# Nine chunks of one unit fetched row by row through SyncE's queue in both attention passes, with GpSimd's gathers of them left out

### What is the reference?

```python
def _gat(x, src, dst, W, att_src, att_dst, bias, n):
    xw = (x @ W).reshape(n, H, D)
    a_src = jnp.einsum('nhc,hc->nh', xw, att_src)
    a_dst = jnp.einsum('nhc,hc->nh', xw, att_dst)
    logits = jax.nn.leaky_relu(a_src[src] + a_dst[dst], NEG_SLOPE)
    m = jax.ops.segment_max(logits, dst, num_segments=n)
    ex = jnp.exp(logits - m[dst])
    s = jax.ops.segment_sum(ex, dst, num_segments=n)
    alpha = ex / (s[dst] + EPS)
    out = jax.ops.segment_sum(xw[src] * alpha[..., None], dst, num_segments=n)
    return out.mean(axis=1) + bias
...
h = jax.nn.relu(_gat(x, src, dst, W1, att_src1, att_dst1, b1, n) + (x @ lW1 + lb1))
out = _gat(h, src, dst, W2, att_src2, att_dst2, b2, n) + (h @ lW2 + lb2)
...
x = _layernorm(x + layers_1_and_2(x), axis=-1)
# third layer: ef = concat(x[src], x[dst]); att = relu(ef @ W_lin.T + b_lin);
# alpha = edge softmax of att over dst; segment_sum(alpha * ef, dst) @ W_out.T + b_out
x = _layernorm(x + layer_3(x), axis=-1)
```

### What does the change do?

For passes 0 and 1, the first nine chunks of unit 123 get a place of their own beside the ring (`side_rows`). In pass 0 SyncE loads their 1152 source indices once. In both passes SyncE's loop becomes two loops of nine turns of six units; behind the store and the own-row load of each unit of these loops (units 6 to 113), SyncE loads ten or eleven indices into registers and issues as many DMAs of one row each (71 floats) from the table into that place, 1152 in a pass. GpSimd issues three gathers for unit 123 instead of twelve. ScalarE waits for the 1152 rows ahead of that unit, copies its logits in two pieces, and TensorE reads the nine chunks from the new place; the counts on the gathers' semaphores are lowered to match. Semaphores that were done with are used again, with new names.

```diff
+    SIDE, SIDES, SIDE_W = NU - 8, 9, 71
+    SIDE_LOOPS = 2
+    SIDE_TURNS = (NU - RING) // RING // SIDE_LOOPS - (1 if SIDE_LOOPS == 2 else 0)
+    SIDE_STEP = SIDES * P // (SIDE_LOOPS * SIDE_TURNS)
+    assert SIDE_LOOPS * SIDE_TURNS * SIDE_STEP == SIDES * P and P % SIDE_STEP == 0 and GW <= SIDE_W <= HALF
+    assert SIDES <= 2 * G and SIDE_TURNS * SIDE_STEP <= G * D
...
+    def came_aside(p, c, count):
+
+        return sum(count(min(SIDES - G * i, G)) for before in range(2) for i in range(-(-SIDES // G))
+                   if (SIDE + i) % RING == c.s and (before < p or before == p and c.at_least(SIDE + i)))
+
     def first_landed(p, c):
 
-        return landed(p, c, 1, 1, 2, 2)
+        return landed(p, c, 1, 1, 2, 2) - 16 * came_aside(p, c, lambda m: 1)
 
     def rest_landed(p, c):
 
-        return landed(p, c, G - 1, LASTC - 1, G - 2, LASTC - 2)
+        return landed(p, c, G - 1, LASTC - 1, G - 2, LASTC - 2) - 16 * came_aside(p, c, lambda m: m - 1)
...
+        side_room = sb_over_x("side_room", [P, SIDES * HALF])
+        sb_over_x("rest_of_x", [P, 1520 - SIDES * HALF])
...
+        side_rows = side_room[:, :].rearrange("p (c w) -> p c w", w=HALF)
+        side_src = logit3[0:SIDE_LOOPS, :, :].rearrange("p c d -> p (c d)").bitcast(I32)[:, 0:SIDE_TURNS * SIDE_STEP]
+        side_in, side_before = (src0_aside0_in, src_aside1_in), (16, 48)
+
+        def beside(c):
+
+            return min(max(SIDES - G * (c.u - SIDE), 0), G) if c.at_least(SIDE) else 0
+
+        def chunk_rows(c, j):
+            if j < beside(c):
+                return side_rows[:, G * (c.u - SIDE) + j, :]
+            return rows_g[:, G * c.s + j, :]
...
+            def fetch_side_rows(p, c, h):
+
+                if SIDE_STEP == P:
+                    k, r0 = c.q - 1, 0
+                else:
+                    k, r0 = c.q - 1 - SIDE_TURNS * h, SIDE_STEP * h
+                t0, t1 = [SIDE_STEP * (c.s + i) // RING for i in range(2)]
+                at = SIDE_STEP * (c.q - 1 - SIDE_TURNS * h)
+                _, nodes = nc.values_load_multi_w_load_instructions(side_src[h:h + 1, bass.ds(at + t0, t1 - t0)],
+                                                                    engines=(mybir.EngineType.SP,))
+                for t, node in zip(range(t0, t1), nodes):
+                    r = r0 + t
+                    sp.dma_start(side_rows[r:r + 1, bass.ds(k, 1), 0:SIDE_W].rearrange("p a w -> p (a w)"),
+                                 tab[p][bass.ds(node, 1), HALF:HALF + SIDE_W]).then_inc(side_in[p], 16)
+
+            def units_aside():
+
+                for u in range(RING):
+                    yield unit(u), None
+                for h in range(SIDE_LOOPS):
+                    with sp.Fori(1 + SIDE_TURNS * h, 1 + SIDE_TURNS * (h + 1)) as q:
+                        for s in range(RING):
+                            yield Unit(q, s), h
+                for u in range(RING * (1 + SIDE_TURNS * SIDE_LOOPS), NU):
+                    yield unit(u), None
+
             for p in range(3):
                 if p == 2:
                     sp.wait_ge(rel_spread, 16 * NU)
@@ -1054,7 +1107,7 @@
                 sp.wait_ge(most_ready, NU * p + 1)
                 sp.sem_inc(go, 1)
                 fetch_cuts(p, unit(2))
-                for c in units(sp):
+                for c, h in units_aside() if p < 2 else ((c, None) for c in units(sp)):
...
+                    if p == 0 and c.below(5) and c.at_least(4):
+                        if SIDE_STEP == P:
+                            asides = src[UE * SIDE:UE * SIDE + SIDES * P].rearrange("(h e) -> h e", h=SIDE_LOOPS)
+                        else:
+                            asides = src[UE * SIDE:UE * SIDE + SIDES * P].rearrange("(k h e) -> h k e", h=SIDE_LOOPS, e=SIDE_STEP)
+                        sp.dma_start(side_src if SIDE_STEP == P else side_src.rearrange("h (k e) -> h k e", e=SIDE_STEP), asides)\
+                            .then_inc(dst_aside_in, 16)
+                    if p == 0 and c.below(RING) and c.at_least(RING - 1):
+                        sp.wait_ge(dst_aside_in, 96 + 16)
                     if not c.below(1):
                         store(p, c.plus(-1))
                         if not c.at_least(NU - RING + 1):
                             fetch_own(p, c.plus(RING - 1))
+                    if h is not None:
+                        fetch_side_rows(p, c, h)
...
-                    for j in range(chunks(c)):
+                    if p < 2 and beside(c) == G:
+                        pool.wait_ge(sums_ready, n - RING + 2)
+                        pool.sem_inc(go, 1)
+                    for j in range(beside(c) if p < 2 else 0, chunks(c)):
...
-                n, at = NU * p + c.u, G * c.s
-                a_src = rows_g[:, :, D + 1:GW]
-                act.wait_ge(rows_in[c.s], rest_landed(p, c))
-                act.wait_ge(first_in[c.s], first_landed(p, c))
+                n, at, m = NU * p + c.u, G * c.s, chunks(c)
+                heads_of = slice(D + 1, GW)
+                if beside(c.plus(1)) > beside(c):
+                    act.wait_ge(side_in[p], side_before[p] + 16 * P * SIDES)
+                if beside(c) < m:
+                    act.wait_ge(rows_in[c.s], rest_landed(p, c))
+                if beside(c) == 0:
+                    act.wait_ge(first_in[c.s], first_landed(p, c))
                 if not (p == 0 and c.below(1)):
                     act.wait_ge(strip_used, n)
                 if not c.below(1):
-                    before = G * c.plus(-1).s + G - 1
-                    nc.scalar.activation(strip[:, 0, :], a_src[:, before, :], ACT.Copy).then_inc(strip_ready, 1)
+                    nc.scalar.activation(strip[:, 0, :], chunk_rows(c.plus(-1), G - 1)[:, heads_of], ACT.Copy)\
+                        .then_inc(strip_ready, 1)
                 else:
...
+                    copied = nc.scalar.activation(strip[:, b + 1:m + 1, :], rows_g[:, at + b:at + m, heads_of], ACT.Copy)
+                copied.then_inc(strip_ready, 1)
                 if not c.at_least(NU - 1):
-                    act.wait_ge(first_in[c.plus(1).s], first_landed(p, c.plus(1)))
-                    nc.scalar.activation(strip[:, G + 1, :], a_src[:, G * c.plus(1).s, :], ACT.Copy)\
+                    if beside(c.plus(1)) == 0:
+                        act.wait_ge(first_in[c.plus(1).s], first_landed(p, c.plus(1)))
+                    nc.scalar.activation(strip[:, G + 1, :], chunk_rows(c.plus(1), 0)[:, heads_of], ACT.Copy)\
                         .then_inc(strip_ready, 1)
...
-                    nc.tensor.matmul(summed[:, :, 0:1], rows_g[:, G * c.plus(-1).s + G - 1, 0:D + 1], of_prev[:, :].unsqueeze(2),
+                    nc.tensor.matmul(summed[:, :, 0:1], chunk_rows(c.plus(-1), G - 1)[:, 0:D + 1], of_prev[:, :].unsqueeze(2),
                                      start=True, stop=False, skip_group_check=True)
...
-                    done = nc.tensor.matmul(summed[:, :, LO[j]:HI[j]], rows_g[:, at + j, 0:D + 1], of[:, j, :, 0:SUBS[j]],
+                    done = nc.tensor.matmul(summed[:, :, LO[j]:HI[j]], chunk_rows(c, j)[:, 0:D + 1], of[:, j, :, 0:SUBS[j]],
```

More of the change, by code:

```diff
@@ L263, in build @@
         row_out = [sb_over_x(f"row_out{k}", [W, D]) for k in range(2)]
-        sb_over_x("rest_of_x", [P, 1520])
+        side_room = sb_over_x("side_room", [P, SIDES * HALF])
+        sb_over_x("rest_of_x", [P, 1520 - SIDES * HALF])
         rows = sb_over_x("rows", [P, RING * G * 2 * D])
@@ L392, in build @@
         x_kept = sem("x_kept")
-        src0_in = sem("src0_in")
+        src0_aside0_in = sem("src0_aside0_in")
         end_in = sem("end_in")
-        src_in = sem("src_in")
+        src_aside1_in = sem("src_aside1_in")
         fills_out = sem("fills_out")
-        dst_in = sem("dst_in")
+        dst_aside_in = sem("dst_aside_in")
         base_in = sem("base_in")
@@ L908, in load_x @@
                 sp.dma_start(x_in_sb[:, e0 * D:e1 * D], x_rows[:, e0 * D:e1 * D]).then_inc(x_moved[min(k, len(XLOADED) - 1)], 16)
-            sp.dma_start(src0_i, src[0:RAW * UE].rearrange("(p e) -> p e", e=P)).then_inc(src0_in, 16)
+            sp.dma_start(src0_i, src[0:RAW * UE].rearrange("(p e) -> p e", e=P)).then_inc(src0_aside0_in, 16)
             load_x(0)
-            sp.dma_start(src_i[:, :], src[0:P * UE].rearrange("(p e) -> p e", p=P)).then_inc(src_in, 16)
+            sp.dma_start(src_i[:, :], src[0:P * UE].rearrange("(p e) -> p e", p=P)).then_inc(src_aside1_in, 16)
@@ L913, in _ @@
             sp.wait_ge(cleared, 1)
-            sp.dma_start(srct_i[0:2, :], src[P * UE:FULL * UE].rearrange("(p e) -> p e", p=2)).then_inc(src_in, 16)
-            sp.dma_start(srct_i[2:3, 0:LAST], src[FULL * UE:E].rearrange("(p e) -> p e", p=1)).then_inc(src_in, 16)
+            sp.dma_start(srct_i[0:2, :], src[P * UE:FULL * UE].rearrange("(p e) -> p e", p=2)).then_inc(src_aside1_in, 16)
+            sp.dma_start(srct_i[2:3, 0:LAST], src[FULL * UE:E].rearrange("(p e) -> p e", p=1)).then_inc(src_aside1_in, 16)
```

(35 more changed lines are left out.)

### Where does the old version spend its time?

How to read it: one execution, slowest core, us unless ns; L and a number is a source line. 1 busy time by engine, 2 the same in 40 slices (tenths; PEclk the granted TensorE clock), 3 DMA queues, 4 the chain that set the end, 5 groups by cost and what they waited for, 6 DMA issues and landing times.

```text
span 7232.5 us, 87092 instructions
## 1 busy us (share of the span) xinstructions
PE 3968.1 (55%) x22163; PEld 3711.2 (51%) x22163; DVE 3740.9 (52%) x9532; ACT 2937.7 (41%) x5706; POOL 4442.3 (61%) x4701
## 2 busy tenths in 40 slices
PE   4455544445555355555555555555666666666666
PEld 3444444444444344444444444444666666666666
DVE  3433333333333344444444444436777777777777
ACT  2222222222222144444444444444555555555555
POOL 4666666666666466666666666645666666666663
PEclk6655555555555555555555556565555555555555
DMA  4322222222222122222222222222222222222221
GB/s 117 71 52 53 52 52 52 52 52 52 54 55 53 39 53 55 55 55 55 55 55 58 56 57 55 55 54 65 75 75 75 75 75 76 75 75 76 77 75 49
DMA packets 329981, 445.96 MB, mean 62 GB/s; under 512 B 139030, under 2 KB 231262, under 8 KB 329320
## 3 DMA queue, kind: packets, MB, share of 16 engines
q0 software_dynamic: 150112, 217.80, 15.6%
q10 hardware_dynamic: 25824, 132.87, 5.9%
q1 hardware_dynamic: 153960, 94.29, 5.1%
HBM read 408.55 MB, written 40.09 MB: 62 GB/s over the span
## 4 chain that ended last, share of the span: by engine, by line
another core or an unknown queue 37%; DVE 27%; issue 21%; ACT 12%; PE 2%; DVEq 1%; ACTq 1%; DMA 0%; SPq 0%; POOLq 0%
DVE most L1380 4%; DVE psum L1375 3%; DVE share L1440 3%; ACT away L1820 3%; ACT L1853 2%; ACT L1857 2%; DVE psum L1695 2%; DVE psum L1705 2%; DVE prob L1641 2%; DVE near L1689 2%; ACT hot_t L1822 1%; DVE mix L1460 1%; DVE low L1630 1%; DVE hot L1659 1%
## 5 line engine op out<-in xcount | busy, mean ns | idle before, releaser
L1124 POOL DMA_INDIRECT rows<-tab,idx_now x4641 | 4392.5, 946 | 2700.3 <-issue 1394.3
L1430 DVE TENSOR_SCALAR share_prev<-psum,prev_all 128x4 f32<-128x4 f32 x258 | 57.2, 222 | 2174.0 <-remote 2165.8
L2238 PE MATMUL psum<-share,rows 128*65 128x132 f32 (+10 forms) x6240 | 1174.4, 380 | 0.5 <-DVE share L1440 0.4
L2363 PE MATMUL psum<-own,hot_t 112*128 112x64 f32 x3126 | 693.9, 420 | 860.1 <-DVE mix L1647 782.0
L2363 PEld LDWEIGHTS psum<-own,hot_t 112*128 112x128 f32 x3126 | 672.0, 329 | 885.2 <-issue 640.8
L2238 PEld LDWEIGHTS psum<-share,rows 128*65 128x65 f32 x6240 | 1090.0, 223 | 6.1 <-DVE share L1440 0.7
L1889 ACT ACTIVATE sums<-psum 65x448 f32<-65x448 f32 x260 | 140.3, 540 | 1962.5 <-remote 1956.0
L2265 PE MATMUL psum<-w_next,turned 65*112 65x72 f32 x262 | 83.6, 422 | 1090.6 <-ACT turned L1893 1090.5
L2379 PE MATMUL psum<-hot,prob 128*128 128x112 f32 x3120 | 665.1, 407 | 4.6 <-DVE prob L1641 4.6
L2379 PEld LDWEIGHTS psum<-hot,prob 128*128 128x128 f32 x3120 | 646.1, 318 | 4.8 <-DVE prob L1641 4.8
L2265 PEld LDWEIGHTS psum<-w_next,turned 65*112 65x112 f32 x262 | 58.2, 282 | 1107.9 <-ACT turned L1893 935.0
(11 more groups left out here) (280 smaller groups left out, 6619.8 us busy)
## 6 DMA issues: line engine op xcount, KB each, us to landing
rel_t<-rel_row ACTq DMA_DIRECT2D x128, 672.0 KB
rows<-tab,idx_now POOLq DMA_INDIRECT x4641
rel_t<-rel_runs ACTq DMA_DIRECT2D x64, 672.0 KB
own<-tab SPq DMA_DIRECT2D x262, 63.0 KB
cut<-cut_row SPq DMA_DIRECT2D x130, 120.2 KB
tab<-row SPq DMA_DIRECT2D x130, 112.0 KB
tab<-row SPq DMA_DIRECT2D x130, 63.0 KB
own<-tab SPq DMA_DIRECT2D x131, 56.0 KB
```

Of the source, the lines that this page charges most:

```text
L1124: nc.gpsimd.indirect_dma_start(rows_of[p][:, G * c.s + j, 0:D] if raw else rows_of[p][:, G * c.s + j, :], None, x if raw else halves[p], b ...
L2238: done = nc.tensor.matmul(summed[:, :, LO[j]:HI[j]], rows_g[:, at + j, 0:D + 1], of[:, j, :, 0:SUBS[j]], start=not opened, stop=j == chunk ...
L2363: done = nc.tensor.matmul(added3[:, j, :], hot_t[k][:, P * j:P * j + P], own3[c.s][:, 0:D], start=True, stop=True)
```

### How fast was the old version?

| what | before |
|---|---|
| median of 3 runs | 7234.94 us |
| profiled execution: its time, its span | 7234.64 us, 7232.5 us |
| POOL busy over the span | 4442.3 us (61%) |
| PE, DVE, ACT busy | 3968.1, 3740.9, 2937.7 us (55%, 52%, 41%) |
| gathers on POOL | 4641 + 48, median 947 ns |
| DMA engines busy, pass 0 (1500 to 2000 us) | 0.25 |
| SyncE waiting for a finished row, 1500 to 2000 us | 145.0 us in 24 waits |
| the same, 3500 to 4000 us (pass 1) | 57.4 us in 13 waits |

### What was predicted before the run?

Gathers on POOL (GpSimd) were taken to pace the kernel where the change acts. From 7234.9 us, 15.6 came off for skipped gathers and 3 was added for shared DMA engines, giving 7222 us, range 7213 to 7290.

### Faster or slower?

The edit cost 5.2% of the run time.

| what | before | with the change |
|---|---|---|
| median, same chip | 7235.46 us (8 runs) | 7607.40 us (8 runs, 7593.56 to 7625.24) |
| ratio, 95% interval | 1 | 1.0515 (1.0503 to 1.0528), slower |
| profiled execution: its time, its span | 7234.64 us, 7232.5 us | 7595.94 us, 7593.9 us |
| one unit in the hardware loop, pass 0, pass 1, pass 2 | 17.83, 17.89, 17.83 us | 18.75, 20.59, 17.84 us |
| SyncE's instructions in the trace | 7479 | 14749 |

What follows compares the result with a forecast made beforehand.

Steps and rivals of the forecast that it cites:

- The pace before: Pass 0: twelve gathers 1.25 us apart plus 3.13 us idle pace a 17.84 us unit; with few gathers, about 9.2 us.
- The gain: Nine gathers fewer in one unit of each attention pass: 8.6 us off pass 0, about 7 off pass 1.
- The comparison of the rows' price with the waits: SyncE, each unit: 5 to 7 us of added rows against 5.2 us waiting; about fits pass 0, tight in pass 1.
- my own price: SyncE's small rows at half of 1.08 us or a little more each: 5 to 7 us added to each unit.
- The allowance of 2 to 4 us for shared DMA engines: Rows share the DMA engines with the gathers in both attention passes: 2 to 4 us added in all.
- The other side: SyncE slow in the steady loop, 2 us over in 108 units of both passes: about 7650 us; chance of slower 0.36.

### Why was the prediction wrong?

**The main cause.** The change made SyncE the engine that sets the pace of both attention passes. It executes a register load and ten or eleven one-row DMAs more for each of 108 units in each pass, and it had too little waiting to put them in. Before, it stood 6.2 us of a unit in pass 0 and 4.4 us in pass 1 ahead of a finished row; with the change it stood 0.15 and 0.04 us, and the units had grown from 17.83 to 18.75 us and from 17.89 to 20.59 us. Over 108 units that is 99 and 292 us. Less 8 to 9 us of gain at unit 123 it is what the passes lost, 79.7 and 284.0 us, but for 11 us of pass 0.

With the same bytes and packets moved in one DMA for each unit, and without the register load, the kernel took 7218.37 us against 7233.23 (ratio 0.9979, 0.9969 to 0.9989). So it is what SyncE has to execute for the rows, and not their traffic. With two rows to a DMA and the register load kept, the units took 17.93 and 18.14 us, and the load took as much of SyncE's time as in the change (2.1 and 2.2 us of a unit against 2.1 in both). So the difference between these two kernels is the number of DMAs.

**The pace before: right as far as tested.** I took it that GpSimd's twelve gathers and the wait behind them pace a unit at 17.84 us, and that a unit with three gathers falls back on the other engines' 9.19 us. With the change that step took 9.55 us in pass 0. With one DMA for each unit it took 9.68 us in pass 0 and 8.88 us in pass 1.

**The gain: right.** I forecast 15.6 us off. With one DMA for each unit in place of the load and the row DMAs, the kernel was 14.9 us below the one before.

**The comparison of the rows' price with the waits: the step that failed.** I added 5 to 7 us of work to each unit. By the standing and the unit lengths it was 7.0 us in both passes (18.75 less 0.15 is 18.6 us at work in pass 0, 11.6 before; 20.55 in pass 1, 13.5 before), the upper end. I then compared this with 5.2 us of waiting in pass 0, said that it about fits and is tight in pass 1, and put nothing for it into the sum. "About fits" was 0.9 us over in pass 0, 99 us in 108 units. "Tight" was 2.7 us over in pass 1, 292 us. Whatever stands over in a loop is paid in every turn, while the gain came once for each pass.

The waits themselves I had too small. The profile's view gave 145.0 us in 24 waits and 57.4 us in 13, and I divided them by 28 units, though every unit has such a wait; counted in all units they are 6.2 and 4.4 us. For pass 1 the table that I had before me said 2.05 us for a unit. By that and my own price 3 to 5 us stood over there, times 108 units 320 to 540 us, and I put none of it down.

**The allowance of 2 to 4 us for shared DMA engines** was not where the loss lay: the run with the same 158588 packets and 94.96 MB on SyncE's queue and one issue for each unit kept the gain.

**The other side was the case that came.** As the strongest way to a slower kernel I named that SyncE is slow already in the steady loop, 4.26 us from its store to its next own-row load: at 1 us or more for a row, 2 us over in each unit of both passes would give about 7650 us. The chance of a kernel slower by over 0.2% stood at 0.36; 7607 us was measured. The direction and the mechanism were those; that the number came so near is in part luck, as it was 0.9 us over in pass 0, with a row at 0.64 us (median), and 2.7 us over in pass 1, with a row at 1.17 us. For the forecast itself I had priced a row by the first units of the pass, 1.08 us for an own-row load, at half of that or a little more. (I took that stretch as free of other traffic; the trace has the pass's first five gathers beside it, from 112.43 us on.) In pass 0 a row took about that, in pass 1 twice as much.

**How it turns into a loss.** In pass 0 SyncE is busy with the row DMAs and so issues the next cut flags late; VectorE waits for them (156.7 us in the 500 us from 1500 on), TensorE's sums follow late, and GpSimd waits for these up to 12.0 us at a time. In pass 1 the profile doesn't name the cut flags, and GpSimd waits up to 8.0 us for the sums (3.3 us before). But between 3505 and 3550 us the chain of work that ended last has SyncE's lines alone: the row DMAs by name with 34.0%, the register load with 13.6%, the time between instructions with 32.1%. The Trainium skill, "Perfetto Trace Analysis", section "DMA Instruction — HWDGE (DVE, Sync)", says that the profiled time of such a DMA is the issuing sequencer's (taking the descriptor generator, using it, pushing the semaphore), and that the transfer is not in it. By that the time of eleven row DMAs that took 13.72 us, with the register instructions between them, is SyncE's own, and the trace agrees as far as it shows it: the next cut flags are issued at 1568.09 us, 0.2 us after the eleventh row.

**The step with a threshold.** With two rows to a DMA, 5.7 DMAs for each unit beside the register load, the kernel was 0.12% above the kernel before (1.0002 to 1.0022), and SyncE stood 1.7 us of a unit in pass 0 and 0.1 us in pass 1. With five more DMAs for each unit it was 5.15% above. Rows one by one in pass 0 alone gave 1.0094 (1.0077 to 1.0111), so each pass pays its own excess.

**What is not the cause.** Fetching the longer loop bodies: with the change's code behind a branch that always jumps, the instruction queue moved 220 packets (49 before, 179 with the change) and the ratio was 0.9997 (0.9987 to 1.0007). In the change itself no instruction packet moved between 1420 and 2300 us, in the second half of pass 0, and the turns there were as long as in the first half (112.4 against 112.5 us). Nor a register load by itself: with one and a single DMA for each unit the ratio was 1.0006 (0.9979 to 1.0034), though that load, of which one value was used, may have been shorter than the change's.

**What stays open.** Once SyncE sets the pace, all of its time counts, also the 2.4 to 2.7 us that it stands in pass 1 at a loop's branch in turns with a fetch. That is at most 0.45 us of a unit, 49 of the 284 us. Why a row costs SyncE nearly twice as much in pass 1 as in pass 0 was not tested, nor why SyncE's instructions are slow beside gathers.

### What carries over to other kernels?

Moving work to an engine that looks idle needs that engine's waiting time for each turn of each loop, compared with the price of the new work in that same loop; what stands over is paid in every turn, and a gain at one unit can't pay for an excess at 108. Count the waits: where a view shows 13 in 28 turns, its total is not the room. Price an instruction in the stretch where it will run, with the neighbours that it will have there, and not where it is seen first. An issue is a cost of its own: the same packets in a tenth of the DMAs, without the register load, cost nothing here.

### What did the runs show of the hardware?

SyncE's sequencer is often slow beside GpSimd's indirect DMAs, and this is not a matter of DMA instructions alone. The line of the own-row load before, over the whole run (duration in ns, least, median, most):

```profile
L1014 SPq FUSED_REGOPS  x262: 4/15/1397, 112.1 to 4781.3; - x131
L1014 SPq MOVE own<-tab x262: 3/698/1397, 112.2 to 4781.4; - x131
L1014 SPq DMA_DIRECT2D own<-tab x262: 4/682/1389, 112.3 to 4781.5; - x131
```

A plain register move has a median of 698 ns and a least value of 3 ns. Counted over the trace of the kernel before, 563 of SyncE's 1096 moves that began within 1.25 us of a gather's start took 0.6 us or more, and 6 of the 29 that began over 2.5 us after the last gather's start and over 1.5 us before the next. In the trace of the change it was 509 of 2574 and 11 of 238. ScalarE's moves in front of its own loads took 29 ns throughout, least, median and most:

```profile
L899 ACTq MOVE rel_t<-rel_row x114: 29/29/29, 271.4 to 4655.4; - x114
```

The delay came in steps of about 0.7 us, on SyncE alone of these two, mostly beside gathers. Gathers alone don't bring it: the six own-row loads at the start of pass 0 (112.3 to 118.8 us) ran beside the pass's first five gathers, and their moves took 42 ns at most. A plan that puts work on SyncE's queue beside gathers has to count with it. What causes it was not tested.

A register load of ten or eleven neighbouring values took 2.03 us in the median of the change, and 2.43 us from 3500 to 4000 us. One of which a single value was used took 0.70 us. The Trainium skill, "DMA: Bandwidth & Descriptors", section "Latency and other measured facts", gives a floor of about 600 ns for a `tensor_load`. The 0.70 us agree with it as a median, while the least value of that load in the trace, 15 ns, lies far below it.

A second delay beside gathers stands in the same traces, and it is part of why the gathers pace the units. In the kernel before, 250 of the 262 units' sums had their last matmul end (by the profile's modelled ends) while gathers ran, and TensorE's semaphore update for them came 8.3 us later in the median, 2.4 us after the last gather's end. For one unit the matmuls ended at 1510.72 us, GpSimd's last gather ahead of its wait at 1516.91 us, and the update came at 1519.24 us. For the other 12 units, with no gather running, it came after 0.014 us. This was not tested by a change either.
